# Weighing in steps of 5, 5, 6, 5, scores between projections, and halved norms in a four-layer perceiver kernel

### What is the reference?

```
x   = x + L0_xattn(layernorm(x), ctx)        # 1 head over own and context rows
x   = x + L0_attn(...);  x = x + L0_ffn(...) # 16 heads; top-k mask
x   = x + L1_xattn(layernorm(x), ctx, mask)  # softmax(x ctx^T) ctx
x   = x + L1_attn(...);  x = x + L1_ffn(...)
x   = x + L2_xattn(layernorm(x), ctx, mask)  # 16 heads, 4 key heads, 128 wide
x   = x + L2_attn(...);  x = x + L2_ffn(...)
x   = x + L3_xattn(layernorm(x), ctx)        # 32 heads, 16 wide
x   = x + L3_attn(...);  x = x + L3_ffn(...)

def layernorm(x): return (x - mean(x)) / sqrt(var(x) + 1e-5)
```

### Which lines change?

The weighing of a quad, 21 matmuls, is cut 5, 5, 6, 5 over the four steps (6, 6, 6, 3 before). The low parts of the values move from GpSimd to VectorE, in two pieces, and the copy of the weighed output moves one step earlier. In pass two, group 0 projects keys and values of two chunks before its scores, and the norm and the turned queries are made meanwhile. Norms write their last operation, their transposes and their copy in halves. Four small attentions put scores and softmax steps between their projections; two of them project values last. The zeroing of the query tile in the third layer's self attention waits for the norm.

```diff
 grouped_stage
+WEIGHED = (0, 5, 10, 16, 21)
-                for k in range(2 * i, min(2 * i + 2, PER)):
-                    last = matmul_parts(nc, ps[6], ...)
+                if i == 2:
+                    pe.wait_ge(c.sem("values_low"), 2 * q + 2)
+                for at in range(WEIGHED[i], WEIGHED[i + 1]):
+                    k, (sv, sp) = at // 3, ((0, 0), (0, 1), (1, 0))[at % 3]
+                    last = nc.tensor.matmul(ps[6], short(value_parts[:, q % 2, sv, k, :]),
+                                            short(probsT[:, q % 2, sp, k, :, :].rearrange("p j t -> p (j t)")),
+                                            start=at == 0, stop=at == 3 * PER - 1)
...
+            def value_lows(q, at):
+                dve.wait_ge(c.sem("values_high"), q + 1)
+                nc.vector.tensor_tensor(short(value_parts[:, q % 2, 1, at, :]), values[:, q % 2, at, :],
+                                        value_parts[:, q % 2, 0, at, :], ALU.subtract).then_inc(c.sem("values_low"), 1)
...
                 lows(n)
+                if q >= 1 and i == 0:
+                    value_lows(q - 1, slice(4, PER))
+                if i == 1:
+                    value_lows(q, slice(0, 4))
...
-        @c.on(nc.gpsimd)
-        def _(pool):
-            for q in range(QUADS):
-                pool.wait_ge(c.sem("values_high"), q + 1)
-                nc.gpsimd.tensor_tensor(short(value_parts[:, q % 2, 1]), values[:, q % 2], value_parts[:, q % 2, 0],
-                                        ALU.subtract).then_inc(c.sem("values_low"), 1)
...
-                if q >= 2 and i == 0:
-                    copy_out(q - 2)
                 highs(n)
+                if q >= 1 and i == QUAD - 1:
+                    copy_out(q - 1)
```

```diff
 sweep_stage, PE (pass two is called with ahead=2)
                 for k in range(PER):
+                    if k == scores_at(g):      # 2 for group 0, else 0
+                        score(g)
                     project(b, g, k, 0, keys_bank[p]).then_inc(c.sem("keys_product"), 1)
                     project(b, g, k, 1, values_bank[p]).then_inc(c.sem("values_product"), 1)
-                    if k == 1:
+                    if k == 0 and scores_at(g):
+                        turn_queries(pe)       # norm's transposes, and the sum of the mask
+                    if k == scores_at(g) + 1:
                         pe.wait_ge(c.sem("probs_ready"), g + 1)
```

```diff
 norm
-        steps[-1]().then_inc(*c.up("normed"))
+        for at in halves:
+            ...
+            last.then_inc(*c.up("normed"))
...
-        pe.wait_ge(*c.at("normed", 1))
-        for i in range(DC):
-            last = nc.tensor.transpose(ps[7][:, i * P:(i + 1) * P], dst[:, i * P:(i + 1) * P], core.ident)
+        for h in range(2):
+            pe.wait_ge(*normed[h])
+            for i in (2 * h, 2 * h + 1):
+                last = nc.tensor.transpose(banks[h][:, i * P:(i + 1) * P], dst[:, i * P:(i + 1) * P], core.ident)
+            last.then_inc(*c.up("normed_turned"))
```

```diff
 l3_attn, PE (l0_attn, l2_attn and l3_ffn in the same manner)
-            made_v = project_rows(core, turned, xnT, ring.take("L3_attn_Wv"), ...)
-            made = project_cols(core, None, xnT, ring.take("L3_attn_Wq") + ring.take("L3_attn_Wk"), ...)
-            out = attend_heads(core, [[t] for t in made[4:]], ...)
+                for j in range(6):
+                    project(j)                 # four of Wq, then Wk
+                for g in range(2):
+                    heads.score(pe, g, c.at("scalar_evacuated", g + 5))
+                    project(g + 6)
+                for g in range(2, 4):
+                    project(g + 6)             # Wv from here
+                    heads.score(pe, g, c.at("scalar_evacuated", g + 5))
+                for g in range(2, 4):
+                    project(g + 8)
+                heads.transpose(pe, 0)
...
 l2_attn, POOL
-            after(pool, core.x_ready)
+            after(pool, turned)
             nc.gpsimd.memset(own_qT[:, :, :].rearrange("p h t -> p (h t)"), 0.0).then_inc(*c.up("zeroed"))
```

More of the change, by code:

```diff
@@ L229, in norm @@
 def norm(core, ready, src, dst, dstT, eps, rms=False, gain=None, shift=None, operands=None, scale=1.0,
-         square=None, busy=6):
+         square=None, busy=6, turn_later=None, second=6):
     nc, ps, c = core.nc, core.psum, core
     stats, moments, spread, rstd = core.norm_tiles
+    halves = [slice(h * D // 2, (h + 1) * D // 2) for h in range(2)]
+    banks = [ps[7], ps[second]]
     c.begin()
@@ L251, in _, with scaled @@
         dve.wait_ge(*c.at("rstd_ready", 1))
[L252 to L255, removed]
+        def scaled(at):
+            if rms:
+                return nc.vector.tensor_scalar(dst[:, at], src[:, at], rstd[:, 0:1], None, ALU.mult)
+            return nc.vector.tensor_scalar(dst[:, at], src[:, at], moments[:, 0:1], rstd[:, 0:1], ALU.subtract, ALU.mult)
         if gain is not None:
[L257 to L263, removed]
-        steps[-1]().then_inc(*c.up("normed"))
+            link(scaled(slice(0, D)))
+            after(dve, operands)
+            if shift is not None:
+                link(nc.vector.tensor_tensor(dst, dst, gain, ALU.mult))
+        for at in halves:
+            if shift is not None:
+                last = nc.vector.tensor_tensor(dst[:, at], dst[:, at], shift[:, at], ALU.add)
+            elif gain is not None:
+                last = nc.vector.tensor_tensor(dst[:, at], dst[:, at], gain[:, at], ALU.mult)
+            else:
+                last = scaled(at)
+            last.then_inc(*c.up("normed"))
+        dve.wait_ge(*c.at("normed", 2))
     @c.on(nc.gpsimd)
@@ L446, in add_to_x @@
     return evacuate
[L449 to L553, removed]
@@ new lines, with __init__, score, transpose @@
+class Heads:
+    def __init__(self, core, tiles, q, k, v, mask, scale, out, value_rows=P):
+        self.core, self.q, self.k, self.v, self.mask = core, q, k, v, mask
+        self.scale, self.out, self.value_rows = scale, out, value_rows
+        self.scores, self.probsT, self.neg_max, self.total, self.inverse = tiles
+    def score(self, pe, g, *ready):
+        after(pe, *ready)
+        for j in range(4):
+            last = pe.matmul(self.core.psum[g][:, j * P:(j + 1) * P], self.q(4 * g + j), self.k(4 * g + j),
+                             start=True, stop=True)
+        last.then_inc(*self.core.up("scores_made"))
+    def transpose(self, pe, g):
+        c = self.core
+        pe.wait_ge(*c.at("probs_normed", g + 1))
+        if g >= 2:
+            pe.wait_ge(*c.at("probsT_copied", g - 1))
+        for j in range(4):
+            last = pe.transpose(c.psum[4 + g % 2][:, j * P:(j + 1) * P], self.scores[:, g, j, :], c.ident)
+        last.then_inc(*c.up("probs_turned"))
+    def weigh(self, pe, g):
+        c, rows = self.core, self.value_rows
+        pe.wait_ge(*c.at("probsT_copied", g + 1))
+        if g >= 2:
+            pe.wait_ge(*c.at("out_copied", g - 1))
+        for j in range(4):
+            if rows == P:
+                to = c.psum[6 + g % 2][:, j * P:(j + 1) * P]
+            else:
+                to = c.psum[6 + g % 2][j * rows:(j + 1) * rows, 0:P]
+            last = pe.matmul(to, self.v(4 * g + j), self.probsT[:, g % 2, j, :], start=True, stop=True)
+        last.then_inc(*c.up("out_made"))
+    def add_mask(self, dve, link, g):
+        c = self.core
+        dve.wait_ge(*c.at("scores_made", g + 1))
+        link(dve.scalar_tensor_tensor(
+            out=self.scores[:, g, :, :], in0=c.psum[g][:, :].rearrange("p (j t) -> p j t", j=4), scalar=self.scale,
+            in1=self.mask.unsqueeze(1).to_broadcast([P, 4, P]), op0=ALU.mult, op1=ALU.add))
+        dve.tensor_reduce(self.neg_max[:, 4 * g:4 * g + 4], self.scores[:, g, :, :], X, ALU.max,
+                          negate=True).then_inc(*c.up("maxima_made"))
+    def normalise(self, dve, link, g):
+        c, own = self.core, slice(4 * g, 4 * g + 4)
+        dve.wait_ge(*c.at("exps_made", 4 * g + 4))
+        link(dve.reciprocal(self.inverse[:, own], self.total[:, own]))
+        dve.tensor_tensor(self.scores[:, g, :, :], self.scores[:, g, :, :],
+                          self.inverse[:, own].unsqueeze(2).to_broadcast([P, 4, P]), ALU.mult).then_inc(
+            *c.up("probs_normed"))
+    def exps(self, act, g):
+        c = self.core
+        act.wait_ge(*c.at("maxima_made", g + 1))
+        for h in range(4 * g, 4 * g + 4):
+            act.activation(self.scores[:, g, h % 4, :], self.scores[:, g, h % 4, :], ACT.Exp,
+                           bias=self.neg_max[:, h:h + 1], accum_out=self.total[:, h:h + 1]).then_inc(
+                *c.up("exps_made"))
+    def copy_probsT(self, act, g):
+        c = self.core
+        act.wait_ge(*c.at("probs_turned", g + 1))
+        if g >= 2:
+            act.wait_ge(*c.at("out_made", g - 1))
+        act.copy(self.probsT[:, g % 2, :, :].rearrange("p j t -> p (j t)"), c.psum[4 + g % 2][:, :]).then_inc(
+            *c.up("probsT_copied"))
```

(166 more changed lines are left out.)

265 lines of the change are left out of this document (159 added, 106 removed).

### Where does the old version spend its time?

One profiled execution on the slowest core, in us unless ns is written; L12 is line 12 of the kernel. 1 busy time (PEld: TensorE's weight loads), 2 busy tenths in 40 slices (PEclk: granted clock), 3 DMA queues, 4 the chain that ended last, 5 costly groups with the idle time before them and its releaser, 6 DMA issues.

```text
span 3138.7 us, 58311 instructions
## 1 busy us (share of the span) xinstructions
PE 3061.0 (98%) x20535; PEld 2470.6 (79%) x20535; DVE 2150.9 (69%) x3536; ACT 1749.0 (56%) x3133; POOL 936.5 (30%) x378
## 2 busy tenths in 40 slices
PE   8999999999999999999989999999998999999998
PEld 6888888887588888888668888888885588888754
DVE  5677677674388888888668888888884365555252
ACT  4445454453344444444257777777773199999422
POOL 4788787781033333333211111111110000000000
PEclk9999999999999999999999999999999999999999
DMA  7555555555666666666564444444432677777653
GB/s 278 180 203 186 186 206 182 188 180 183 226 200 187 187 197 188 196 185 178 164 195 118 105 108 112 111 102 111 118 84 94 218 178 188 188 187 185 206 200 138
DMA packets 471324, 535.58 MB, mean 171 GB/s; under 512 B 227552, under 2 KB 329952, under 8 KB 458272
## 3 DMA queue, kind: packets, MB, share of 16 engines
q1 hardware_dynamic: 471200, 533.99, 57.0%
HBM read 377.88 MB, written 156.01 MB: 170 GB/s over the span
## 4 chain that ended last, share of the span: by engine, by line
PE 92%; DVE 4%; ACT 2%; DMA 1%; issue 1%; POOL 0%; SPq 0%; DVEq 0%; ACTq 0%
PE banks L92 20%; PE banks L94 20%; PE banks L93 20%; PE banks L2201 7%; PE banks L2215 6%; PE banks L1587 6%; PE banks L351 2%; PE banks L388 2%; PE banks L430 2%; PE banks L601 1%; PE banks L2501 1%; PE banks L1609 1%; PE banks L873 1%; ACT scores L527 0%; PE banks L2044 0%
## 5 line engine op out<-in xcount | busy, mean ns | idle before, releaser
L905 POOL TENSOR_TENSOR rnorm<-sumsq,minus_half 128x32 f32<-128x32 f32 (+1 forms) x196 | 669.7, 3427 | 179.2 <-DVE sumsq L962 168.8
L92 PE MATMUL banks<-w,col_parts 128*128 128x512 f32 x1568 | 612.7, 391 | 0.0
L94 PE MATMUL banks<-w,col_parts 128*128 128x512 f32 x1568 | 610.7, 389 | 0.0
L93 PE MATMUL banks<-w,col_parts 128*128 128x512 f32 x1568 | 610.4, 389 | 0.0
L2272 ACT ACTIVATE probs<-banks 128x1024 f32<-128x1024 f32 x392 | 400.2, 1025 | 21.4 <-PE banks L2201 1.7
L2251 DVE CAST keysT<-turned 64x2048 fp32r<-64x2048 f32 x196 | 239.3, 1221 | 175.2 <-PE banks L2215 172.1
L94 PEld LDWEIGHTS banks<-w,col_parts 128*128 128x128 f32 x1568 | 294.3, 188 | 61.6
L93 PEld LDWEIGHTS banks<-w,col_parts 128*128 128x128 f32 x1568 | 294.4, 188 | 59.8
L92 PEld LDWEIGHTS banks<-w,col_parts 128*128 128x128 f32 x1568 | 294.4, 188 | 59.9
L1642 DVE CUSTOM_DVE_ANT_0 probs<-banks,mask 128x896 f32<-128x896 f32 x224 | 244.1, 1090 | 119.5 <-PE banks L94 111.9
L1705 POOL TENSOR_TENSOR value_parts<-values,value_parts 128x896 fp32r<-128x896 f32 x56 | 118.8, 2121 | 651.5 <-ACT value_parts L1736 651.5
(11 more groups left out here) (405 smaller groups left out, 5646.0 us busy)
## 6 DMA issues: line engine op xcount, KB each, us to landing
weight_ring<-in_weights SPq DMA_DIRECT2D x98, 1024.0 KB, 4.9
rows<-in_ctx_rows SPq DMA_DIRECT2D x196, 256.0 KB, 3.2
narrow_keys<-turned SPq DMA_DIRECT2D x98, 512.0 KB, 2.9
grouped_keys<-turned SPq DMA_DIRECT2D x392, 128.0 KB, 2.1
keysT<-grouped_keys SPq DMA_DIRECT2D x56, 896.0 KB, 6.5
turned<-narrow_keys SPq DMA_DIRECT2D x196, 256.0 KB, 4.0
raw_cols<-in_ctxT_chunks SPq DMA_DIRECT2D x194, 256.0 KB, 3.3
narrow_values<-values SPq DMA_DIRECT2D x98, 272.0 KB, 2.1
```

Source lines behind the costliest of these rows:

```text
L92: nc.tensor.matmul(out, short(sh), short(mh), start=start, stop=False)
L93: nc.tensor.matmul(out, short(sh), short(ml), start=False, stop=False)
L94: return nc.tensor.matmul(out, short(sl), short(mh), start=False, stop=stop)
L905: nc.gpsimd.tensor_tensor(rnorm[p][:, :], sumsq[p][:, :], core.minus_half[:, 0:heads], ALU.pow).then_inc(c.sem("rnorm_ready"), 1)
```

### How fast was the old version?

| What | Value |
|---|---|
| Time, median of 3 runs | 3138.92 us (3138.39 to 3140.09) |
| Profiled execution, its own time | 3140.02 us |
| Span of that execution | 3138.7 us |
| Granted TensorE clock, mean | 0.995 of full speed |
| PE busy | 3061.0 us, 98% |
| DVE busy | 2150.9 us, 69% |
| ACT busy | 1749.0 us, 56% |
| POOL busy | 936.5 us, 30% |
| PE, share of the chain that ended last | 92% |
| Grouped attention, 1700 to 1800 us | PE 99.86, DVE 82.55, ACT 74.09, POOL 16.43 us of 100 us |
| Value low parts on POOL (L1705) | 56 times, mean 2121 ns |
| One halvable norm tail (near 725.65 us) | DVE L255 0.55 us, PE L280 0.66 us, ACT L287 0.60 us |

### Faster or slower?

Faster: a run takes 1.6% less time than it did.

The changed kernel takes 3089.52 us (median of 4 runs, 3087.78 to 3092.7). The kernel before takes 3139.51 us (median of 4, the three runs given above and one more, 3138.39 to 3141.6). The ratio is 0.9841, with a 95% interval from 0.9824 to 0.9858. That is 50 us less, where 3099 us had been forecast. The profiled execution took 3092.7 us with a span of 3091.0 us.

What follows compares the result with a forecast made beforehand. TensorE was taken to bound both sweeps and the grouped attention, leaving only its waits and idle stretches to win. Savings of 17, 9, 4, 3.5, 3, 0.5 and 4 us summed to 41 us, less a little: 3099 us (3082 to 3118).

Steps and rivals of the forecast that it cites:

- even weighing steps: Grouped attention: steps of 5, 5, 6, 5 matmuls, all longer than the DVE chain, save 0.3 us for 56 quads, 17 us.
- moving the subtraction to VectorE: Grouped attention: ends the 1.15 us standstill of a tiny DVE operation beside GpSimd; priced within the same 17 us.
- VectorE has room for the value pieces: Grouped attention: value low parts add about 1.2 us a quad to DVE; 12.4 of 13.4 us stay below the period.
- The strongest way to the other side: Grouped attention: DVE's value pieces delay the next masking, 1.2 us for 56 quads, +67 us, 3182 us; slower given 0.04.
- two chunks' projections: Before pass two: two projections of 5.5 us fill TensorE's gap up to the mask's sum, saving 9 us.
- the last self attention: Last self attention: projecting values last hides the softmax; 12 of 16.0 us remain before the down projection, saving 4 us.
- the other small attentions: Second layer's small attention (so called there) saves 3.5 us, the last block 3 us, the first attention 0.5 us.
- eleven halved norms: Norms across the kernel: eleven halved norms save an estimated 0.4 us each, 4 us.
- A little for new waits.: Whole kernel: a small unsized deduction from the 41 us sum of savings, for waits the change might add.

### Why was the prediction right, and where its steps were off?

The forecast was 3099 us with 3082 to 3118 us; 3089.52 us was measured. The main cause is the grouped attention, 22.8 of the 47.7 us by which the span became shorter. There a quad went from 13.74 to 13.35 us, because TensorE no longer loses 0.17 us at the end of its short step, where it waited for VectorE, nor 0.17 us at the first weighing of a quad, where it waited for ScalarE's copy. The gain in median time was 50 us where 40 us had been forecast: the grouped attention gave 5.8 us more than its term and three of the small attentions together 6.7 us more, while new waits took more than the little that was allowed for them.

- **That even weighing steps remove about 0.3 us of waiting from each of 56 quads, 17 us.** The size was 22.8 us. The reading was right that steps with 3 matmuls are shorter than VectorE's chain: they last 2.89 us where their work is 2.72 us (a full step of 3.40 us less three matmuls of 0.23 us). That was one half of the loss, 0.17 us a quad. The second half of the loss was put in the wrong place. The prediction gave it to VectorE's tiny operation that stands still beside GpSimd's subtraction. With the uneven cut put back and the subtraction still on VectorE, the step of that stall lasted 3.84 us without a stall; it lasted 3.85 us with it in the kernel before. The half was the first weighing of a quad, which waited for ScalarE's copy of the last output. Both halves are visible in the kernel before (timeline):

```profile
2109.44 1.16 DVE L1657 TENSOR_TENSOR probsT<-banks,probsT 128x512 fp32r<-128x512 f32 x2
...
2110.71 0.75 PEld L1587 LDWEIGHTS banks<-tables,probs 128*128 128x128 f32 x7 [0.38 <-issue]
...
2110.89 0.58 ACT L1742 COPY outT<-banks 128x512 f32<-128x512 f32 x1
...
2111.59 0.19 PEld L92 LDWEIGHTS banks<-probsT,value_parts 128*128 128x128 f32 x1
```

  VectorE's low parts end at 2110.60 us, and the weight load that ends the short step starts behind them, at 2110.71 us. The copy ends at 2111.47 us and the weighing's load starts at 2111.59 us, 0.17 us later than it does when the bank is free (0.88 us behind the first load of the transposes instead of 0.71 us). With the uneven cut and everything else changed, putting the copy back one step cost 8.8 us of the stretch from first to last transposes; with the even cut it cost nothing (741.7 us both ways; the old place was run once). So either the earlier copy or the even cut removes that wait. The cut then removes the other half, 10.6 us. With at most 3.3 us for the stall this is the whole of the 22.8 us.

- **That moving the subtraction to VectorE takes away a stall worth part of those 0.35 us.** In the kernel before, the stall was worth 3.3 of 764.5 us at most, so this step of the prediction had the wrong price. The stall becomes decisive with even steps: the even cut alone, with GpSimd's subtraction in one piece, made the kernel 13.8 us slower than before (3154.09 against 3140.25 us). The changed kernel with that subtraction on GpSimd in one piece took 3131.33 us, and in two pieces 3091.04 us. On GpSimd two pieces are what is needed; with two pieces VectorE and GpSimd are all the same here, and one piece on VectorE was not tried. The prediction gave the cut and the move one price together and named no dependence of one on the other; that the move and not only the cut was in the change was needed for its 17 us.

  The Trainium skill, SBUF — State Buffer, "Who interferes with whom", says that a VectorE instruction with two SBUF inputs contends with a GpSimd instruction that reads SBUF, and that the one that is second waits for the whole of the other. The traces agree: in the kernel with the even cut and one long subtraction on GpSimd the tiny operation lasts 0.16 us alone, and 1.56 us when it starts 0.57 us into a subtraction of 2.12 us. The masking, with one input in PSUM, kept its 1.09 us.

- **That VectorE has room for the value pieces.** Right. VectorE is busy 86.1 of 100 us (1700 to 1800 us) and the steps are 3.17, 3.60, 3.40 and 3.17 us, the work of 5, 5, 6 and 5 matmuls and no more. The strongest way to the other side, a late masking in each quad for 3182 us, did not come.

- **That two chunks' projections fill the gap ahead of pass two's scores, 9 us.** The stretch became 10.4 us shorter, and with the old entry put back alone it was 9.5 us longer again.

- **That the last self attention gives 4 us.** 4.5 us in the traces, 4.2 us with the old attentions put back. In two other profiled kernels with the same code there it took 74.1 us instead of 72.4 us, so the size is good to about 2 us.

- **That the other small attentions give 3.5, 3 and 0.5 us** (the self attention of the third layer, which the prediction calls the second's, the last block, and the first self attention). They were mis-sized: 6.3, 4.9 and 2.5 us in the traces, and 5.9, 4.1 and 2.6 us with the four old attentions put back, which cost 16.7 us of median time in all, the last self attention with them. In the third layer's, one part is the norm: its last operation took 2.00 us beside GpSimd's zeroing of the query tile and takes 0.73 us in halves now that the zeroing waits. What makes up the rest was not taken apart.

- **That eleven halved norms give 0.4 us each, 4 us.** 0.24 to 0.25 us each, and with all norms whole again the kernel took 3091.3 us, 1.8 us more than changed, within the spread of its runs.

- **"A little for new waits."** The term was too small: it was 4.5 us in the profiled execution, between the third layer's norm and the first transposes. Nothing of the change acts there but the halved norm. The operands that VectorE needs first landed 9.99 us after the norm's start where it had been 8.37 us, TensorE idled 4.1 us instead of 2.3 us, and soon after ran at the low clock for some 3 us. Timeline and windows of the changed kernel (the windows give length, busy times of PE, PEld, DVE, ACT and POOL, the granted clock, the DMA share and GB/s):

```profile
1566.91 0.29 DVE L2012 TENSOR_TENSOR both<-gain 128x128 f32<-128x128 f32 x1 [7.49 <-DMA bv<-in_L_xattn_rows]
...
1575.06 0.66 PE L1944 MATMUL banks<-tables,q 128*128 128x128 f32 x4 [4.11 <-DVE q L2002]
...
1575.56 5.30 PE L1937 MATMUL banks<-weight_ring,xnT 128*128 128x512 f32 x8
```

```profile
1575.00:1581.00 6.00, 5.94 (x14) 2.89 (x15) 3.22 (x10) 1.11 (x2) 1.14 (x2) 0.72 1.08 340
```

  A projection of 3.60 us took 5.30 us, part of it at the lower of TensorE's two levels (1.2 and 2.4 GHz): the granted clock was 0.50 from 1577 to 1579 us and 1.00 again from 1580 us. In the other profiled kernels this stretch took from 34.7 to 38.9 us, and its length goes with the mean granted clock more than with the landing. At 1.00 it took 33.9 us (before, landing after 8.37 us) and 34.7 us (landing after 9.15 us); at 0.95 it took 35.1 to 37.9 us, at 0.91 38.3 and 38.4 us (the changed kernel), at 0.87 38.9 us (landing after 9.23 us). The 35.1 us are of a kernel whose code there is that of the kernel before, so the same code differs by more than 1 us, and the 4.5 us are no fixed price of the change. Why the operands landed later was not tried.

### What carries over to other kernels?

Where a matmul engine is full and each step also waits for another engine's chain, cut the filler work so that every step is longer than that chain; the even cut was worth 10.6 us of 752 us here. Look at every buffer that frees one step late before a wait is given to the engine that the row names. And test the parts of a rebalancing together: the even cut alone made this kernel 14 us slower, because a long GpSimd operation now began 0.36 us later in a step that was one matmul shorter. Cutting that operation in two, or moving it to VectorE in two pieces, was the missing half.

### What did the runs show of the hardware?

- A GpSimd subtraction of 128x896 (2.12 us) held a 128x1 VectorE operation with two SBUF inputs for 1.56 us; the same work in two pieces (2.27 us in all) held it for 0.68 us.
- A weight load that waits costs TensorE less than its wait, by some 0.2 us. Hidden under the last matmul of the scores it starts 0.21 us ahead of its first transpose (2107.64 and 2107.85 us before the change); after a wait it starts 0.03 us ahead (2104.40 and 2104.43 us), so a wait uses up that lead first. Waits of 0.23, 0.38 and 0.81 us made their steps about 0.04, 0.17 and 0.62 us longer.
- GpSimd's zeroing of 128x2048, which reads nothing and takes 1.80 us, stretched a VectorE scaling of 128x512 with one SBUF tensor input, which started 0.08 us after it, from 0.55 to 2.00 us. The Trainium skill, SBUF — State Buffer, "Who interferes with whom", says that a VectorE operation in a two-port mode contends with GpSimd and that the one that issues second is blocked for the whole instruction. The trace agrees roughly, as the scaling ended 0.28 us after the zeroing; that the scaling runs in such a mode was not tested.
